# Layer 1's head difference and sum of squares on DVE, its inverse root and scaling on GpSimd, with setup, early loads, masks and order changed too

## What was changed

Five things are changed. (1) In layer 1 the difference of the two heads of a pair, its square and the sum of squares are made by DVE, the sum in one reduction; GpSimd keeps the inverse root and the scaling, with the factor `1 - LAMBDA_INIT` folded into the sum's scale. (2) The setup block is gone: its loads, clears (now all on GpSimd) and the bias table are done inside the token stage of layer 0. (3) Q, K and V of the first units are loaded by the sync engine during groups 4 to 6 of the token stage, in both layers. (4) The causal mask is added by four matmuls over 64 rows each in place of two over 128. (5) Layer 1 takes its blocks in the order 0, 7, 1, 6, ... in place of 7, 0, 6, 1, ..., and the planner's costs and targets are others, for both layers.

```diff
-    return k if layer == 0 else (NB - 1 - k // 2 if k % 2 == 0 else k // 2)
+    return k if layer == 0 else (k // 2 if k % 2 == 0 else NB - 1 - k // 2)
...
-        "take": 1221, "nmax": 1225, "nlast": 1350, "split": 1300, "onorm": (613, 1056), "final": 300, "add": 1600,
-        "nsub": 2480, "perm": 6480, "orms": 8540, "rows": 4000, "seen": 310, "told": 80, "rows_in": 2100, "mb_in": 5700, "q_in": 3000, "kv": 3300}
+        "take": 1221, "nmax": 1600, "nlast": 1900, "split": 1300, "onorm": (613, 2300), "final": 300, "add": 1000,
+        "nsub": 2560, "perm": 6480, "orms": 5700, "rows": 4000, "seen": 310, "told": 80, "rows_in": 2100, "mb_in": 5700, "q_in": 3000, "kv": 3300}
...
-        with nc.Block() as block:
-            @block.sync
-            def _(sp):
-                for dst, src in loads:
-                    sp.dma_start(dst, src).then_inc(weights_in, 16)
...
+                    def fill(f):
+
+                        if f == 0:
+                            pool.memset(QN[:, :, :, :, :, :].bitcast(F32), 0.0)
+                            pool.memset(QP[:, :, :, :, :].bitcast(F32), 0.0)
+                            pool.memset(ones_row[:, :], 1.0)
+                        elif f < 3:
+                            pool.memset(KS[:, f - 1, :, :].bitcast(F32), TWO_ONES)
+                            pool.memset(KR[:, f - 1, :, :].bitcast(F32), TWO_ONES)
+                        else:
+                            pool.memset(VV[:, :, :, :], 0.0)
...
+                    if layer == 0:
+                        for to, src in first_loads:
+                            sp.dma_start(to, src).then_inc(first_in, 16)
...
+                    for f in range(2, GROUPS):
+                        store_v(f)
+                        store_gate(f - 2)
+                        store_qk(f // 2, f % 2)
+                        if f == 4:
+                            if layer == 0:
+                                sp.wait_ge(setup_done, 1)
+                            sp.wait_ge(qk_stored, QKS * 2 + 1)
+                            sp.wait_ge(v_stored, 32 + 1)
+                            load_kv(layer, sp, 0)
+                        elif f > 4 and f < GROUPS - 1:
+                            for u in range(2 * (f - 5), 2 * (f - 4)):
+                                load_q(layer, sp, u)
...
-                    if layer == 0:
-                        act.wait_ge(setup_done, 2)
-
                     def body(kind, f, p, k):
-                        if kind == "expert" and layer == 0 and type(f) is int and f == GROUPS - 1:
-                            if k == 0:
-                                act.wait_ge(qk_stored, QKS * 2 + 1)
-                                act.wait_ge(v_stored, 32 + 1)
-                                load_q(0, act, 0)
-                                load_kv(0, act, 0)
-                            elif k < QR:
-                                load_q(0, act, k)
...
+                        if kind == "expert" and layer == 0 and k % 2 == 1 and type(f) is int and f == 0:
+                            attention_tables(k)
...
+            def mask_rows(pe, it, which):
+
+                for part in range(2):
+                    for hh in range(2):
+                        rows = slice(hh * HALF, (hh + 1) * HALF)
+                        last = pe.matmul(bank[:, 2 * it.n + hh, :].rearrange("p (h c) -> p h c", h=4), mask_b[rows, 0, part, :],
+                                         mask_b[rows, which, part, None, :].broadcast_to([HALF, 4, P]), start=False,
+                                         stop=part == 1, skip_group_check=True)
+                return last
...
                 if masked:
-                    for hh in range(2):
-                        last = pe.matmul(bank[:, 2 * it.n + hh, :].rearrange("p (h i) -> p h i", h=4), eye_b[:, :],
-                                         mask_b[:, 1:2, :].broadcast_to([P, 4, P]), start=False, stop=True,
-                                         skip_group_check=True)
+                    last = mask_rows(pe, it, 2)
...
                 def _(sp):
-                    if layer == 1:
-                        for u in range(2, QR):
-                            load_q(layer, sp, u)
...
                             pool.wait_ge(on_ready, u + 1)
-                            both = ON[:, :, :].rearrange("p (a two) d -> p a two d", two=2)
-                            pool.tensor_tensor(OD[:, :, :], both[:, :, 0, :], both[:, :, 1, :], ALU.add)
-                            pool.drain()
-                            pool.tensor_tensor(OQ[:, :, :], OD[:, :, :], OD[:, :, :], ALU.mult)
-                            pool.drain()
-                            for width in (8, 4, 2):
-                                pool.tensor_tensor(OQ[:, :, 0:width], OQ[:, :, 0:width], OQ[:, :, width:2 * width], ALU.add)
-                                pool.drain()
-                            pool.tensor_tensor(SS[:, :], OQ[:, :, 0], OQ[:, :, 1], ALU.add)
-                            pool.drain()
-                            pool.tensor_scalar(SS[:, :], SS[:, :], 1.0 / VD, EPS, ALU.mult, ALU.add)
+                            pool.tensor_scalar(SS[:, :], SS[:, :], 1.0 / (VD * KEEP * KEEP), EPS / (KEEP * KEEP), ALU.mult, ALU.add)
                             pool.drain()
                             rsqrt(pool, RS[:, :], SS[:, :], rms_tmp[:, :], fused=False)
-                            pool.tensor_scalar(RS[:, :], RS[:, :], 1.0 - LAMBDA_INIT, None, ALU.mult)
-                            pool.drain()
...
                                 dve.drain()
+                                if u:
+                                    dve.wait_ge(o_normed, u)
+                                both = ON[:, :, :].rearrange("p (a two) d -> p a two d", two=2)
+                                dve.tensor_tensor(OD[:, :, :], both[:, :, 0, :], both[:, :, 1, :], ALU.add)
+                                dve.drain()
+                                dve.tensor_tensor(OQ[:, :, :], OD[:, :, :], OD[:, :, :], ALU.mult)
+                                dve.drain()
+                                dve.tensor_reduce(SS[:, :], OQ[:, :, :], AX.X, ALU.add)
+                                dve.drain()
                                 dve.sem_inc(on_ready, 1)
```

More of the change, by code:

```diff
@@ L45 @@
 UNITS = B * NB
+KEEP = 1.0 - LAMBDA_INIT
 SLOTS2 = 3
@@ L89, in far_keys @@
     return [(0, width)] if width <= 512 else [(0, 512), (512, width)]
-COST = {"far": 270, "near": 1290, "maxt": 880, "mstore": 400, "mb": 700, "av": 870, "mrow": 110, "oback": 440, "oturn": 110, "oproj": 430,
-        "mask": 450, "evict": 1028, "nexp": 1068, "ocopy": 600, "oturned": 277, "mcopy": 277,
-        "take": 1221, "nmax": 1225, "nlast": 1350, "split": 1300, "onorm": (613, 1056), "final": 300, "add": 1600,
-        "nsub": 2480, "perm": 6480, "orms": 8540, "rows": 4000, "seen": 310, "told": 80, "rows_in": 2100, "mb_in": 5700, "q_in": 3000, "kv": 3300}
+COST = {"far": 270, "near": 1290, "maxt": 880, "mstore": 400, "mb": 700, "av": 930, "mrow": 110, "oback": 440, "oturn": 110, "oproj": 430,
+        "mask": 480, "evict": 1028, "nexp": 1068, "ocopy": 600, "oturned": 277, "mcopy": 277,
+        "take": 1221, "nmax": 1600, "nlast": 1900, "split": 1300, "onorm": (613, 2300), "final": 300, "add": 1000,
+        "nsub": 2560, "perm": 6480, "orms": 5700, "rows": 4000, "seen": 310, "told": 80, "rows_in": 2100, "mb_in": 5700, "q_in": 3000, "kv": 3300}
 SHAPE = {"max": "rows", "exp": "rows", "av": "columns"}
-SWITCH = {"rows": {"columns": 115, "all": 120}, "columns": {"rows": 175, "all": 180}, "all": {"rows": 90, "columns": 90}}
+SWITCH = {"rows": {"columns": 135, "all": 130}, "columns": {"rows": 200, "all": 185}, "all": {"rows": 90, "columns": 90}}
 AIM = [
[L99 to L104, removed]
+    {"perm": (-0.46, -5.89), "near": (3.3, 1.47), "nmax": (-1.27, -6.03), "max": (-0.24, 0.64),
+     "maxt": (-2.47, 4.86), "mrow": (2.12, 6.96), "msplit": (-2.63, -2.42), "mb": (-2.49, -2.92),
+     "nsub": (2.21, 2.13), "nexp": (8.92, -2.71), "exp": (0.87, 0.62), "av": (6.59, 2.98),
+     "out": (6.92, -1.59)},
+    {"max": (-0.94, 0.96), "mrow": (-5.54, -2.26), "msplit": (-1.51, -3.76), "exp": (1.3, 0.81),
+     "av": (4.27, -0.7), "out": (2.15, 1.46)}]
+NEAR_BY, STAY = (178, 222), (0.27, 1.3)
 class Task:
@@ L167, in attention_tasks @@
                 columns = 2 * step.part[2] * step.part[4]
-                cost = columns * 0.258 + (COST["mask"] + SWITCH["rows"]["all"] if step.jb == ib else 0)
+                cost = columns * 0.258 + (COST["mask"] if step.jb == ib else 0)
                 taken.append(ring(step, cost, "dve", columns * 1.035 + 160, loaded, i / len(m), [(last("mrow", u - 2), seen)])[1])
@@ L195, in attention_tasks @@
                 for c in range(2):
-                    cost = COST["far"] + (COST["mask"] + SWITCH["rows"]["all"] if layer == 1 and jb == ib else 0)
+                    cost = COST["far"] + (COST["mask"] if layer == 1 and jb == ib else 0)
```

(90 more changed lines are left out.)

56 lines of the change are left out of this document (10 added, 46 removed).

## What the kernel has to compute

```python
# x: (4, 1024, 128). Two layers: LayerNorm, attention, then x + s * silu(ffn).
xn = _layernorm(x)
s = _L0_attn_ref(xn, ...)      # 16 heads of 8, scores + relative positions, softmax over all 1024 keys
g = _silu(_L0_ffn_ref(xn, ...))  # top-1 of 8 experts, 128 -> 128
x = x + s * g
xn = _layernorm(x)
# layer 1: 16 causal softmaxes of head width 8, taken in 8 pairs
scores = jnp.einsum('bhqd,bhkd->bhqk', q, k)
attn = softmax(scores + causal).reshape(B, H, 2, S, S)
w = attn[:, :, 0] - lam * attn[:, :, 1]
o = jnp.einsum('bhqk,bhkd->bhqd', w, v)                  # 8 heads of 16
o = o * lax.rsqrt(jnp.mean(o * o, -1, keepdims=True) + EPS)
o = o * (1.0 - LAMBDA_INIT)
s = o.reshape(B, S, 128) @ Wo.T
g = _silu(_L1_ffn_ref(xn, ...))  # top-2 of 8 experts, 128 -> 256 -> 128, gelu
x = x + s * g
```

## The kernel as it stood

| | before |
|---|---|
| time, median of three runs | 2192.43 us (2192.4 to 2195.33) |
| the profiled execution: its time, its span | 2193.76 us, 2190.9 us |
| busy over the span | PE 1803.9 (82%), DVE 1298.0 (59%), ACT 1201.3 (55%), POOL 1174.1 (54%) |
| stretch 18 to 260 us, token stage of layer 0 | PE 159.17 of 242.00, DVE 83.77, POOL 79.76, granted clock 0.82 |
| stretch 300 to 1230 us, attention of layer 0 | PE 830.76 of 930.00, POOL 714.88, ACT 668.67, DVE 651.57 |
| stretch 1310 to 1590 us, token stage of layer 1 | PE 267.34 of 280.00 |
| stretch 1660 to 1900 us, attention of layer 1 | PE 205.44 of 240.00, DVE 168.13, ACT 138.94, POOL 117.91, granted clock 0.92 |
| stretch 1900 to 2130 us, the same | PE 194.27 of 230.00, DVE 155.00, ACT 129.12, POOL 106.56, granted clock 0.91 |

### Profiler output for the unedited kernel

How to read it: one execution, slowest core, us unless ns; L and a number is a source line. 1 busy time by engine, 2 the same in 40 slices (tenths; PEclk the granted TensorE clock), 3 DMA queues, 4 the chain that set the end, 5 groups by cost and what they waited for, 6 DMA issues and landing times. The chain is left out here.

```text
span 2190.9 us, 79090 instructions
## 1 busy us (share of the span) xinstructions
PE 1803.9 (82%) x33856; PEld 1340.6 (61%) x33856; DVE 1298.0 (59%) x1867; ACT 1201.3 (55%) x1441; POOL 1174.1 (54%) x1723
## 2 busy tenths in 40 slices
PE   3788079999898898898888859999958978878885
PEld 2666067777777776777777636666725545545553
DVE  4444067777577666776676424454467857657671
ACT  1332047777676777676767623444425645545563
POOL 4343168888587858777787621212004535445454
PEclk9888579999899999899999869999969989989997
DMA  1445412222321241221111121222321121211100
GB/s 54 138 121 144 137 50 61 64 64 81 85 62 58 63 103 55 64 64 56 52 53 57 50 78 58 61 70 66 97 63 25 28 60 32 49 31 28 28 23 14
DMA packets 166287, 139.57 MB, mean 64 GB/s; under 512 B 91713, under 2 KB 157138, under 8 KB 160450
## 3 DMA queue, kind: packets, MB, share of 16 engines
q1 hardware_dynamic: 145710, 100.76, 15.8%
q10 hardware_dynamic: 14868, 21.33, 3.9%
q0 software_dynamic: 5376, 12.59, 2.2%
HBM read 90.72 MB, written 43.12 MB: 61 GB/s over the span
## 5 line engine op out<-in xcount | busy, mean ns | idle before, releaser
L1304 ACT ACTIVATE a_EX<-bank 128x1024 f32<-128x1024 f32 x624 | 614.3, 1025 | 260.9 <-PE bank L1155 210.6
L1423 DVE TENSOR_TENSOR a_PM<-bank,a_PM 128x1024 f32<-128x1024 f32 x336 | 401.0, 1221 | 123.6 <-PE bank L1155 109.9
L1251 POOL TENSOR_TENSOR a_SN<-a_SN,a_MB 128x1024 f32<-128x1024 f32 x176 | 420.8, 2425 | 59.3 <-DMA a_MB<-m_dram 57.5
L1446 DVE TENSOR_REDUCE a_M<-bank 128x2 f32<-128x1024 f32 (+3 forms) x304 | 342.1, 1165 | 145.9 <-PE bank L1171 92.5
L1386 PE MATMUL bank<-a_EX,VV 128*32 128x128 f32 x9984 | 370.3, 293 | 1.9 <-issue 0.9
L1386 PEld LDWEIGHTS bank<-a_EX,VV 128*32 128x32 f32 x9984 | 277.9, 117 | 53.4 <-issue 26.9
L1155 PE MATMUL bank<-QS,KS 51*128 51x128 bf16 (+1 forms) x4992 | 238.0, 232 | 83.4 <-DMA QS<-a_MP 36.8
L1155 PEld LDWEIGHTS bank<-QS,KS 51*128 51x128 bf16 (+1 forms) x4992 | 159.5, 101 | 176.0 <-issue 48.7
L1300 ACT ACTIVATE a_SN<-bank 128x1024 f32<-128x1024 f32 x176 | 177.1, 1026 | 83.2 <-PE bank L1145 81.1
L1145 PE MATMUL bank<-QP,rel_t 112*128 112x32 bf16 x5632 | 198.3, 177 | 7.0 <-issue 6.7
L1308 ACT ACTIVATE a_SN<-a_SN 128x1024 f32<-128x1024 f32 x176 | 184.4, 1057 | 16.9 <-POOL a_SN L1251 16.4
(11 more groups left out here) (152 smaller groups left out, 2508.2 us busy)
## 6 DMA issues: line engine op xcount, KB each, us to landing
a_MB<-m_dram SPq DMA_DIRECT2D x32, 1024.0 KB, 5.0
QS<-q_dram SPq DMA_DIRECT2D x176, 96.0 KB, 3.0
KS<-k_dram ACTq DMA_DIRECT2D x14, 768.0 KB
q_dram<-t_PARTS SPq DMA_DIRECT2D x32, 192.0 KB, 2.8
k_dram<-t_PARTS SPq DMA_DIRECT2D x16, 384.0 KB, 2.9
QS<-a_MP SPq DMA_DIRECT2D x384, 2.0 KB
KR<-kr_dram ACTq DMA_DIRECT2D x8, 576.0 KB
q_dram<-t_PARTS SPq DMA_DIRECT2D x32, 128.0 KB, 2.4
```

The lines of the kernel that those rows point to most:

```text
L1251: pool.tensor_tensor(near_view(sn), near_view(sn), as_near(MB[:, :, :], it.part), ALU.add)\
L1304: act.activation(as_banks(EX[:, it.need % ER[layer]], part), by_head, ACT.Exp, scale=SCALE).then_inc(act_done, 1)
L1423: dve.tensor_tensor(pm, mb.rearrange("p hh (k i) -> p hh k i", k=4), pm, ALU.max).then_inc(max_used, 1)
L1446: dve.tensor_reduce(target.rearrange("p (hh k) -> p hh k", hh=2)[:, :, p0:p0 + g], mb[:, :, 0:g * width].rearrange("p hh (k j) -> p hh k j ...
```

## Forecast, written ahead of the run

Setup bound the start; a store, then DVE's maxima, layer 1's attention start; PE (85% busy), waiting on maxima, output chain and switches, its steady part. Gains 13 + 5 + 5 + 2 + 12 + 8 = 45 us: 2147 us, range 2115 to 2173.

## Measured

The kernel now needs 4.0% less time.

The changed kernel took 2101.26 us (2094.6 to 2113.97 in four runs), the kernel before 2192.41 us in the same comparison: a ratio of 0.9598, 95% interval 0.9541 to 0.9654.

The account below looks back on a forecast made before the run.

Parts of the forecast that it names:

- Setup: Start of the kernel: without the setup block the first load of x goes out at about 1.5 us, not 17.89; 16 us less.
- Clears and tables inside layer 0's token stage: Token stage of layer 0: clears and table work reappear there, with GpSimd busy 80 us of 242 and DVE 84; costs 3 us.
- The last gate before layer 1's attention: Start of layer 1's attention: its 5.79 us wait for a store behind loads of Q, K, V goes; about 5 us less.
- Layer 0's attention: Layer 0: 2 us less counted for the earlier loads.
- a way to be slower: Layer 0's 930 us of attention ordered 3% worse by new targets, DVE's extra 40 us between its maxima: 2205 us; slower 0.04.
- Masks in 64-row pieces: Layer 1's attention: masks keep the array shape of the scores beside them; of 37.2 and 7.4 us gaps, 12 us less.
- The norm split: Layer 1's attention: chain to the turned output 1.6 us shorter, DVE gains 40 us of work; net 8 us less.
- Block 0 first: Start of layer 1's attention: ACT starts earlier, not after DVE's 17.19 us reducing the largest block's pieces; 5 us less.

## Review

### Why the prediction was wrong

The direction was right, and the size was half of what came: 45 us forecast, 91 measured. By stage the spans of the two profiled executions differ by 95.4 us. The main cause is the new order of work from the planner, 40 to 44 us, for which the sum had no term beyond 5 us for taking block 0 first: with the old order put back into layer 0's attention that stage was 20 us longer, and with the old order put back into layer 1's it was 20 to 24 us longer. It is followed by the setup block (16.5 us, read from where the first load of x stands; no run put the block back), the norm split (13.7 us by itself), the loads taken off ACT (about 10 us) and the gate that no longer waits in layer 1 (5.2 us).

- **Setup, 16 us forecast.** Right: the first load of x is issued at 1.38 us in place of 17.89, so 16.5 us.
- **Clears and tables inside layer 0's token stage, forecast to cost 3 us.** This step failed, and in sign: the stage became 15.6 us shorter. It read the stage's busy shares (GpSimd 80 us of 242) and never looked at the stage's end. There twelve loads of Q, issued by ACT, held ACT's queue for 37.93 us, and the gates behind them came after 44 us of idle time. With the loads put back on ACT alone, the stage took 235.0 us against 223.3 to 226.7. That is still 4 us shorter than before the change, although the clears and tables are in it. The Trainium skill says of DMAs issued from several engines, in "DMA: Bandwidth & Descriptors", section "Issuing engines are not separate DMA queues", that the time to initiate one is usually small relative to the DMA itself. Most issues here were short (0.67 us each when the sync engine issued eight in 5.33 us), but the first of the twelve took 24.31 us, where the median of these loads on ACT's queue from issue to landing was 3.7 us; the measurement decides. In the changed kernel an issue on the sync engine's queue takes 22.08 us at the same place, behind the loads of K and V, so the wait was moved to an engine that owed no gate. PE's last matmuls start about 18 us later into the stage for the early loads, and the stage ends about 28 us sooner after them.
- **The last gate before layer 1's attention, 5 us forecast.** Right: the wait of 5.79 us for a store became 1.26 us for ACT, and the stage 5.2 us shorter.
- **Layer 0's attention, forecast to gain 2 us, by the earlier loads.** This step failed. It named the planner's new targets only as a way to be slower (3% of 930 us, which is 28 us; how 2205 us for the kernel follows from it, it does not say) and gave them no gain. The stage fell from 1018.4 to 996.0 us with the same 22848 matmuls, and with the old order put back alone it took 1017.6 us. PE's matmuls waited 41.2 to 42.6 us for DVE's maxima in the old order and 27.8 to 31.2 in the new, but PE's whole time without matmuls fell by 8 us only. The other 12 of the 20 us are PE's busy time for the same matmuls, at a granted clock of 0.91 to 0.92 in the old order and 0.92 to 0.93 in the new; why it fell stays open. That the earlier loads gained 2 us there is not borne out: with the loads back on ACT the stage took 996.9 us.
- **Masks in 64-row pieces, 12 us forecast.** This term was too large: with the old masks put back alone, layer 1's attention took 561.1 us against 556.8 to 560.1, so 1 to 4 us, where those three traces are 3.3 us apart. It priced gaps at PE's weight loads as time of the stage. Of its 37.2 us of gaps before the scores' loads, 10.8 are one gap before the very first of them, as the stage begins, which the masks do not touch (26.4 us without it). The gaps at the masks did close: 14.0 us before the masks' loads became none, and 25.0 us before the scores' loads became 15.0. This agrees with the Trainium skill, "TensorEngine Tiling (Array Packing)", section "Key Properties", where a change of the tiling mode drains the engine. The stage, bound in turn by DVE and by the output chain, kept nearly all of its length: PE was busy 11.2 us less and stood 6.9 us longer without matmuls.
- **The norm split, 8 us net.** The mechanism was right and the size too small: alone in the kernel before it took 13.7 us off the stage. PE's wait for the turned output fell from 55.6 to 21.3 us while its waits for DVE's maxima rose by 25.0. The term counted 40 us of added work on DVE, and 28 came. What the sum had no term for is that the split and the order belong together. With the norm put back on GpSimd under the new order, the stage took 627.9 us, 71 more than with it and 35 more than before any change, and PE waited 68.8 us for the turned output in place of 14.8: that order pays only with the short chain. An order planned anew for the long chain was not tried.
- **Block 0 first, 5 us, and no other term for the order in layer 1.** This step failed too, by what it left out. With the old order put back, block order included, the stage took 580.4 us against 556.8 to 560.1, so the order as a whole is worth 20 to 24 us where the norm is split. PE's matmuls waited 57.3 us for DVE's maxima in the old order and 34.5 in the new. The first exponential came 29.6 us into the stage in the old order and 25.3 in the new, so about 4 us earlier; what the block order gives by itself was not separated.

The range failed with these misses. Layer 0's two stages were put at 1 us of loss together and gave 38.

### What to carry to other kernels

Look at the last microseconds of each stage on every engine before pricing what is moved into it: an engine that issues loads while it still owes the stage its last result can end the stage late, whatever its busy share says. Moving the issues can move the wait with them (24.31 us on ACT's queue before, 22.08 us on the sync engine's after), so ask what stands behind them on the new queue. A merged line of issues hides which one was long; a narrow window shows it. Where a fixed order of work is planned from a cost table, a new table is a change by itself, here as large as any change of instructions, and an instruction change and its order have to be priced together (the norm alone gave 14 us, the order without it lost 35). A gap closed on the busiest engine was worth little here (24 us of gaps before weight loads, 1 to 4 us of the stage), because that engine then waited for others.

### What the runs showed of the hardware that was not expected

- The first issue behind the loads of K and V in layer 0's token stage took 22 to 26 us in all eight traces, whichever queue it was on: 24.31, 24.00 and 25.61 us on ACT's queue, where it was a load of Q, and 22.08 to 22.95 us on the sync engine's in the five kernels that load early, where it was a store of V. The eleven loads of Q behind it on ACT's queue took 1.2 us each to issue, and those that the sync engine issued in groups 5 and 6 took 0.67. No run here tells what it waited for.
- While that issue stood on ACT's queue, the sync engine was slow as well: three issues of stores of K took it 19.88 us (18.65 with the loads put back on ACT), and 1.80 us in the changed kernel.
- GpSimd stood still for 9.2 to 10.5 us between two of its first copies at the start of layer 0's attention, in all eight traces, with no wait that the profile shows. No run here tells why; it is in every kernel and changes no comparison.
- The same order of work in layer 0's attention took from 994.4 to 1006.4 us in five traces of kernels that do not differ in that stage, so a difference of less than about 12 us in it cannot be read from one trace.
